# The first half of the values' weight on ScalarE's DMA queue

**Trace summary.** The page is one execution under the profiler, slowest core; times in us unless marked ns, Lnnn a source line. Parts: engine busy times, 40 slices in busy tenths (PEclk is TensorE's granted clock), DMA queues, the critical chain, the costliest instruction groups (busy, mean ns, idle before and its releaser), DMA issues.

```text
span 497.6 us, 19095 instructions; the slowest of 8 cores (493.9 to 497.6 us)
## 1 busy us (share of the span) xinstructions
PE 477.2 (96%) x7772; PEld 214.9 (43%) x7772; DVE 273.1 (55%) x563; ACT 302.4 (61%) x382; POOL 103.6 (21%) x163
## 2 busy tenths in 40 slices
PE   4999999999999999999999999999999999999996
PEld 3446454444444444444434444433434344343443
DVE  4548758684674456555345334424244485786737
ACT  2363662655666556666776677687776776776740
POOL 0043642232222221123102210201202022021123
PEclk9999999999999999999999999999999999999999
DMA  7958682533142123216100021100023333423114
GB/s 216 274 175 171 191 217 75 182 90 62 45 110 63 45 88 106 68 45 161 54 2 3 8 80 45 43 3 3 23 66 149 108 107 112 147 86 109 66 45 170
DMA packets 30198, 47.44 MB, mean 95 GB/s; under 512 B 14624, under 2 KB 14752, under 8 KB 29984
## 3 DMA queue, kind: packets, MB, share of 16 engines
q1 hardware_dynamic: 30112, 46.22, 31.3%
HBM read 34.67 MB, written 8.39 MB: 87 GB/s over the span
## 4 chain that ended last, share of the span: by engine, by line
PE 81%; DVE 9%; issue 5%; DMA 2%; DVEq 1%; ACT 1%; POOL 0%; SPq 0%; ACTq 0%; POOLq 0%
PE PSF L680 47%; PE PSO L715 14%; PE PSS L692 13%; PE PSR L721 6%; DVE X L848 2%; DMA wv_sb<-wv 2%; DVE T L834 2%; DVE R L864 1%; DVE XG L794 1%; DVE xb L809 1%; DVE QA L868 1%; DVE R L856 1%; DVE S L852 1%; PE PSS L680 0%; PE PSR L680 0%
## 5 line engine op out<-in xcount | busy, mean ns | idle before, releaser
L896 ACT ACTIVATE PT<-PSS 128x1024 f16<-128x1024 f32 (+1 forms) x320 | 270.0, 893 | 136.1 <-PE PSS L692 135.5
L937 POOL TENSOR_TENSOR PT<-PT,cst_sb 128x256 f16<-128x256 f16 x128 | 89.9, 714 | 352.0 <-ACT PT L896 351.2
L680 PE MATMUL PSF<-XG,wqk 128*32 128x512 f16 x2048 | 129.8, 380 | 0.7 <-DVE XG L794 0.5
L715 PE MATMUL PSO<-PT,V 128*32 128x512 f16 (+3 forms) x1280 | 89.0, 350 | 1.9 <-DVE QA L868 1.7
L692 PE MATMUL PSS<-QA,KT 64*128 64x512 f16 (+3 forms) x640 | 86.9, 349 | 0.6 <-ACT QA L906 0.4
L680 PEld LDWEIGHTS PSF<-XG,wqk 128*32 128x32 f16 x2048 | 59.6, 97 | 50.3 <-issue 12.0
L680 PE MATMUL PSF<-Weff,XG 128*32 128x512 f16 x1024 | 67.7, 380 | 2.9 <-DVE XG L794 2.1
L680 PE MATMUL PSF<-wv_sb,XG 128*32 128x512 f16 x960 | 62.9, 389 | 2.7 <-DMA wv_sb<-wv 1.3
L721 PE MATMUL PSR<-PT,ones 128*32 128x512 f16 (+3 forms) x640 | 60.6, 347 | 0.0
L680 PE MATMUL PSF<-wo_sb,QA 128*32 128x512 f16 x896 | 56.0, 380 | 1.4 <-DVE xb L809 0.7
L692 PEld LDWEIGHTS PSS<-QA,KT 64*128 64x128 f16 x640 | 20.4, 94 | 68.1 <-issue 67.9
(11 more groups left out here) (59 smaller groups left out, 260.6 us busy)
## 6 DMA issues: line engine op xcount, KB each, us to landing
wqk<-wqk SPq DMA_DIRECT2D x32, 512.0 KB, 3.4
out<-xb SPq DMA_DIRECT2D x32, 256.0 KB, 2.4
xin<-x SPq DMA_DIRECT2D x28, 256.0 KB, 3.9
wbuf<-wT SPq DMA_DIRECT2D x16, 256.0 KB, 3.8
wv_sb<-wv SPq DMA_DIRECT2D x4, 512.0 KB, 11.3
wo_sb<-wo SPq DMA_DIRECT2D x1, 2048.0 KB, 9.3
XG<-x SPq DMA_DIRECT2D x4, 256.0 KB, 3.3
D<-disha SPq DMA_DIRECT2D x2, 256.0 KB, 14.4
```

The costliest lines, as they stand in the source:

```text
L680: ins = pe.matmul(ps(n)[QW * q:QW * q + QW, :], l[:, QW * q:QW * q + QW], r, start=ec == 0, stop=ec == chunks(TILES[n]) - 1)
L715: pe.matmul(PSO[QW * q:QW * q + QW, off:512], V[:, sc, c:c + QW], PT[:, slot, i, q // 2, off:512], start=head and i == 0, stop=tail and i ...
L896: act.activation(PT[:, b % NPT, i, :, off:512], PSS[:, 2 * i:2 * i + 2, off:512], AF.Exp, bias=-2.0, scale=0.125).then_inc(s_exp, 1)
L937: pool.tensor_tensor(a, a, tri2, ALU.mult).then_inc(s_mask, 1)
```

**Starting point.**

| | before |
|---|---|
| time, median of 3 runs | 499.64 us (498.27 to 499.69) |
| the profiled execution's own time | 499.11 us |
| span of its slowest core (493.9 to 497.6 us over the cores) | 497.6 us |
| TensorE busy | 477.2 us (96%) |
| ScalarE busy | 302.4 us (61%) |
| VectorE busy | 273.1 us (55%) |
| DMA queue, share of 16 engines | 31.3%, 46.22 MB |
| chain that ended last: PE / DVE / issue / DMA | 81% / 9% / 5% / 2% |
| DMA wv_sb<-wv, 4 transfers of 512 KB | 11.3 us from issue to landing (median) |

**Computes.**

```
xn  = layernorm(x)                                    # x: 8 x 2048 x 1024, f16
q, k, v = xn @ wq.T + bq, xn @ wk.T + bk, xn @ wv.T + bv   # 16 heads of 64
att = softmax(q k^T / 8 + causal mask) @ v
s   = att @ wo.T + bo
g   = silu(xn @ weight.T + pooled(xn) @ disha)        # pooled: sums over 16 groups of 64
out = x + s * g
```

**Patch.** SyncE's list no longer issues the two transfers of weight half 0. ScalarE issues them before anything else, ahead of its activation table load; half 1 stays with SyncE. The order that Plan gives is not recomputed, and the semaphores and the waits on them are the same.

```diff
@@ sync_program
-                elif t[0] == "WV":
+                elif t[0] == "WV" and t[1] == 1:
                     _, h, i = t
                     sp.dma_start(out=wv[:, h, 4 * i:4 * i + 4], in_=wv_d[h][:, 4 * i:4 * i + 4]).then_inc(s_wv[h][i], 16)
@@ scalar_program
         @block.scalar
         def scalar_program(act):
+
+            for i in range(2):
+                act.dma_start(out=wv[:, 0, 4 * i:4 * i + 4], in_=wv_d[0][:, 4 * i:4 * i + 4]).then_inc(s_wv[0][i], 16)
             act.preload_act_table_set(LOG_SET)
             act.wait_ge(s_cst, 1)
```

**Predicted.** TensorE is all but gapless from about 24 us, so only that stretch's start can move. An earlier weight (-0.87 us) and a later x tile 1 (+1.0) sum to about +0.1 us: 499.8 us, range 498.3 to 501.6.

**Effect.** Change in run time: +0.78%.

With the change the kernel takes 502.75 us (median of 4 runs, 502.56 to 503.87) against 499.24 us (median of 4). The ratio, taken over all pairs of runs and not of the two medians, is 1.0078, 95% interval 1.0055 to 1.0100: slower by about 3.9 us (the medians are 3.5 us apart). The prediction was 499.8 us, range 498.3 to 501.6.

The account below looks back on a forecast made before the run.

Parts of the forecast that it names:

- The gain side: Opening, first value matmuls: an earlier weight returns at most 0.87 us, nearly all reaching the end; weight no longer last.
- tile 1 late by 1.0 us: Opening, x tile 1's transfer: sharing engines with the weight, it completes at 8.2 us, 1.0 us late, moving the whole chain.
- The frame of the prediction: Opening before TensorE's gapless stretch: earlier weight against later x tile 1, -0.87 + 1.0, about +0.1 us.
- Even shares: DMA engines in the opening: the 1 MB weight on a second queue shares evenly, so tile 1 completes after about 1.16 MB.
- Bytes ahead as the clock: DMA engines in the opening: 0.58 MB through tile 1, about 1.16 MB with the weight's share, moved by 8.2 us.
- The way to the slower side: Opening: larger weight packets take over half, tile 1 lands at 9.8 us, 2.6 us late; 501.4 us; slower overall 0.19.

**Why the prediction was wrong.**

**The main cause.** The 1 MB of weight, issued at the very start on a second queue, shares the 16 DMA engines with the three small transfers on which the first work depends: x tile 0, the constants and x tile 1. Over the eight cores their median arrival (seen as the start of the work that needs them) moved from 4.04, 4.40 and 6.69 us to 7.40, 9.26 and 11.25 us. So the first value matmuls moved from 9.50 to 14.18 us, and the keys' and queries' matmuls, from which TensorE is nearly gapless, from 20.51 to 25.10. What follows takes 474.4 us in the median in both kernels, so the delay reaches the end. The time went up by about 3.9 us (ratio 1.0078). That is less than the median core's 4.6 us because the metric is the slowest core, and the core that was slowest before moved less (core 4 from 497.6 to 500.7 us, against core 1 from 494.4 to 500.8). On core 3, the slowest with the change, 1.6 us more than before also fell behind the opening (476.1 us against 474.5); cores 1, 4 and 7, at most 0.4 us shorter, show no such growth.

The runs show the cause from two sides. With the weight put ahead of the x tiles on SyncE's single queue, and no second queue at all, the kernel took 1.0079 of its former time, the same loss. With the weight kept on ScalarE's queue, but issued only after tile 0 and the constants and with SyncE's later transfers held until it was in, the first value matmuls were back at 10.16 us and the ratio fell to 1.0029. So the loss comes not from the queue, nor from ScalarE as issuer, but from what stands on the engines beside or ahead of the x tiles. The Trainium skill, "DMA: Bandwidth & Descriptors", section "Rules for kernel authors", says that spreading transfers over issuing engines does not help bandwidth, since all run on the same 16 DMA engines and interleave. The trace agrees: from 3 to 5 us the two queues each moved 87 packets and took 62.0% and 25.2% of the 16 engines' time, and the rate from 4 to 8 us was 237 GB/s with the change and 218 with the weight first on one queue.

**The gain side held as far as it was tried.** The prediction took 0.87 us as the most that an earlier weight returns (the slowest core's wait for it), and said that the weight would no longer be the last to come. With the change the first value matmuls indeed wait for XG, the transposed tile 0, on all eight cores and no longer for the weight; before, four of the eight had waited for it. No run shows the 0.87 us by itself.

**The term that failed: tile 1 late by 1.0 us.** On the same core (core 4) it was late by 11.62 - 7.22 = 4.40 us. The frame of the prediction stands: its sum, gain against lateness, with 4.40 in place of 1.0 gives -0.87 + 4.40 = +3.5 us, and the first value matmuls of that core moved by 14.44 - 10.81 = 3.63 us. To get the 1.0 us, the prediction counted the bytes that stand ahead of tile 1 in its own queue with tile 1 itself (0.58 MB), added as much of the weight, and looked up when so many bytes had moved. Two things were wrong with that.

- Even shares. From 3 to 5 us the weight had 0.35 MB of the 0.51 moved, not half, and the constants landed only when all but 8 of its 288 packets were through. The full 1.05 MB was the right entry for tile 1.
- Bytes ahead as the clock. In the kernel before, tile 1 came at 7.22 us, when 102 GB/s x 4 us + 170 x 3.22 = 0.96 MB had moved, though only 0.58 MB stood up to its end. So transfers issued behind it had begun before it was complete, as the rows of the kernel before already showed. With the change tile 1 came on core 3 at 11.59 us, after 92 x 4 + 237 x 4 + 252 x 2 + 309 x 1.59 = 2.3 MB, though 1.63 MB stood up to its end with the whole weight counted.

With both set right, tile 1 is due when 0.96 + 1.05 = 2.0 MB have moved. The kernel before had moved that much by 10.8 us (1.68 MB by 10 us, then 410 GB/s), which makes tile 1 3.6 us late; 4.40 us were measured.

**A term that was missing: the constants.** They come with one short transfer (68 KB), and 28 warm-up matmuls, which the kernel places ahead of the first transposes, wait for them. They moved from 4.40 to 9.26 us, more than either tile (medians). On three of the eight cores (2, 5 and 6) they set the start, as on core 6 with the change:

```profile
9.21 3.14 PE L627 MATMUL PSS<-cst_sb 128*128 128x128 f16 x28 [9.21 <-DMA cst_sb<-cst]
...
10.75 0.53 DVE L756 TENSOR_SCALAR xn<-xin,mv,rstd 128x1024 f16<-128x1024 f16 x1
...
12.15 0.81 PE L636 MATMUL PSS<-cst_sb,xn 128*128 128x128 f16 x8
```

Tile 0 was normalised at 11.28 us there, but the transposes began at 12.15, with no idle time before them, after the warm-up matmuls. On the other five cores, the four slowest among them, it was tile 1.

**The way to the slower side** that the prediction named (the weight's larger packets take more than their half and tile 1 waits for all of it: 9.8 us, 501.4 us) is close to what came about: the weight took more than half, and all of it had moved when tile 1 came. It was too small, since tile 1 came 1.8 us later still, and it had been given too little chance. Its reason, the size of the packets, is not borne out: with the weight's packets cut to 1 KB, smaller than the x tiles', the weight still had 0.86 of the 1.31 MB moved from 3 to 9 us, against 0.97 of 1.39 MB with the change.

**What stays open.** By which rule the engines share two queues. One packet in turn, which the counts of 87 and 87 suggest, doesn't hold: with the weight's packets cut to 1 KB the weight moved 857 packets to SyncE's 348 from 3 to 9 us, against 264 to 337 with 4 KB packets; tile 1 came at 12.36 us in the median, and the ratio was 1.0096. The same page of the Trainium skill, section "Queues, rings and completion order", says that an engine drains a whole packet, typically some 9 to 17 descriptors, from one queue before it turns to the next; its packet is such a group, not the single pieces that the profile counts. Turns of that kind, with more pieces in each as the pieces are smaller, would fit these counts; no run here isolates it. Why transfers from behind tile 1 moved before it was complete also stays open: that the 16 engines do not keep step would explain it, but the rows here do not tell the engines apart.

**What to carry to other kernels.**

In these runs a second queue brought no second set of DMA engines: before moving a large transfer to one, list the small transfers that the first instructions wait for, and count the whole of the large transfer as standing ahead of them. Take arrival times from the rows by all bytes moved up to an arrival, not by the bytes ahead in the queue: before the change tile 1 came when 0.96 MB had moved, though 0.58 MB stood up to its end. An early issue pays only if what it overtakes is not needed sooner; a late one on a second queue can in turn starve behind the first queue's bulk, as it did when the weight was issued after tile 0 and the constants with SyncE's queue left to run (505.22 us).

**What was unexpected in the hardware.**

- Issued late beside a full queue, the weight waited long: issued from 5.12 us on ScalarE's queue (core 7, after tile 0 and the constants), no packet of it moved from 7 to 9 us while SyncE's queue moved 297, and TensorE waited 3.5 to 7.3 us for it over the eight cores. With SyncE's later transfers held back, the same weight, issued from 4.61 us, had 0.50 of the 0.62 MB that moved from 7 to 9 us (core 7). What made it wait was not tried.
- The first 16 value matmuls took 1.05 us on some cores and 1.90 on others in the same execution (with the change, cores 3 and 4), though the windows from 14 to 18 us give a granted clock of 1.00, the upper of the two levels, on both. Before the change one core of eight was at 1.90, with it four (and one at 1.73). This goes with a longer opening on those cores: core 1 took 10.53 us from the first value matmuls to the keys' and queries' before, and 11.84 after. Why they differ was not tried.
